# A recurrence whose TensorE matmuls take each 24-column moving operand twice (48 columns)

**Trace summary.** One profiled execution on the slowest core, in us unless ns is written; L12 is line 12 of the kernel. 1 busy time (PEld: TensorE's weight loads), 2 busy tenths in 40 slices (PEclk: granted clock), 3 DMA queues, 4 the chain that ended last, 5 costly groups with the idle time before them and its releaser, 6 DMA issues. The chain is left out here.

```text
span 6685.5 us, 348101 instructions
## 1 busy us (share of the span) xinstructions
PE 6175.3 (92%) x146092; PEld 4989.1 (75%) x146092; DVE 4767.4 (71%) x26672; ACT 2625.0 (39%) x11278; POOL 232.0 (3%) x1036
## 2 busy tenths in 40 slices
PE   5999999999999999999999999999996999999999
PEld 4888888888888888888888888888884555555555
DVE  6777777777777777777777777777775666556666
ACT  1444444444444444444444444444442333333333
POOL 0000000000000000000000000000000000000000
PEclk6656565555556555655555555655566999999999
DMA  2000000000000000000000000000002101010111
GB/s 67 10 17 10 17 20 11 17 11 17 10 20 10 17 10 17 10 17 20 11 17 10 17 10 20 10 17 10 17 10 72 32 33 36 33 36 26 39 39 35
DMA packets 65454, 143.33 MB, mean 21 GB/s; under 512 B 7440, under 2 KB 7440, under 8 KB 63888
## 3 DMA queue, kind: packets, MB, share of 16 engines
q1 hardware_dynamic: 63888, 120.88, 5.8%
HBM read 87.04 MB, written 33.82 MB: 18 GB/s over the span
## 5 line engine op out<-in xcount | busy, mean ns | idle before, releaser
L566 PEld LDWEIGHTS psum<-mem,w1m_hi 128*128 128x128 f16 x32768 | 1821.9, 103 | 467.6 <-DVE mem L404 438.1
L566 PE MATMUL psum<-mem,w1m_hi 128*128 128x24 bf16 x32768 | 1930.0, 181 | 204.8 <-DVE mem L404 178.4
L566 PEld LDWEIGHTS psum<-hid,w2t_hi 128*128 128x128 f16 x32768 | 1836.3, 103 | 349.6 <-DVE hid L514 341.9
L566 PE MATMUL psum<-hid,w2t_hi 128*128 128x24 bf16 x32768 | 1970.3, 181 | 104.1 <-DVE hid L514 41.3
L566 PE MATMUL psum<-hid,w2t_lo 128*128 128x24 bf16 x32768 | 1950.0, 180 | 0.2 <-issue 0.2
L566 PE MATMUL psum<-mem,w1m_lo 128*128 128x24 bf16 x32768 | 1909.2, 180 | 0.0
L566 PEld LDWEIGHTS psum<-hid,w2t_lo 128*128 128x128 f16 x32768 | 1859.8, 104 | 0.3 <-issue 0.3
L566 PEld LDWEIGHTS psum<-mem,w1m_lo 128*128 128x128 f16 x32768 | 1835.6, 103 | 0.0
L344 ACT ACTIVATE hid<-pre_sum 128x16 f32<-128x16 f32 x4096 | 805.1, 216 | 1045.3 <-DVE pre_sum L507 1023.7
L507 DVE TENSOR_REDUCE pre_sum<-psum 128x16 f32<-128x64 f32 x4096 | 816.4, 223 | 485.9 <-PE psum L566 482.8
L514 DVE TENSOR_TENSOR hid<-hid 128x16 f32<-128x16 f32 x8192 | 954.7, 171 | 0.0
(11 more groups left out here) (212 smaller groups left out, 7111.5 us busy)
## 6 DMA issues: line engine op xcount, KB each, us to landing
xa<-in_x SPq DMA_DIRECT2D x72, 256.0 KB, 4.2
rows_l<-x SPq DMA_DIRECT2D x9, 2048.0 KB, 9.8
xc<-in_x SPq DMA_DIRECT2D x68, 256.0 KB, 3.5
x<-xo SPq DMA_DIRECT2D x65, 256.0 KB, 2.9
xr<-x SPq DMA_DIRECT2D x64, 256.0 KB, 2.7
out<-o SPq DMA_DIRECT2D x64, 256.0 KB, 2.1
adj_sb<-in_adj SPq DMA_DIRECT2D x1, 4096.0 KB, 13.2
adj_m<-in_adj SPq DMA_DIRECT2D x1, 4096.0 KB, 22.0
```

The lines of the kernel that those rows point to most:

```text
L566: last = nc.tensor.matmul(banks[m // per][:, at:at + W], w[i][:, k, m * P:(m + 1) * P], parts[:, k, :, :], start=first and m % per == 0 an ...
```

**Old kernel.**

| what | value |
|---|---|
| time, median of 3 runs | 6686.61 us (6685.62 to 6687.15) |
| the profiled execution's own time | 6687.23 us |
| its span | 6685.5 us |
| TensorE matmuls: busy, share, count | 6175.3 us, 92%, 146092 |
| TensorE weight loads | 4989.1 us, 75%, 146092 |
| VectorE | 4767.4 us, 71% |
| ScalarE | 2625.0 us, 39% |
| four groups of L566 matmuls, 32768 each, mean of one | 180 to 181 ns |
| granted clock, mean of the span | 0.67 |
| granted clock, 300 to 1300 us / 3500 to 4500 us / 5400 to 6600 us | 0.58 / 0.57 / 0.99 |

**Computes.**

```python
# block 1, for each of 1024 tokens; memory is [8, 512]
def step(memory, token):
    h = concatenate([token, memory], -1)           # [8, 1024]
    h = gelu(h @ W1.T + b1)                         # [8, 1024]
    proposed = h @ W2.T + b2                        # [8, 512]
    g = sigmoid(proposed)
    memory = memory * (1.0 - g) + proposed * g
    return memory, memory
x = x + scan(step, zeros, relu(layernorm(x)))
# block 2
h = relu(layernorm(x))
x = x + attention(h, adj, W_lang, W_grav, W_V, W_O)
```

**Patch.** Both layers' matmuls get a moving operand with one more dimension of size 2 and stride zero, so that the same 24 columns stream twice, 48 in all. The result takes six slots instead of three. An output tile has eight slots in PSUM instead of four: slots 0 to 2 the first copy, 3 to 5 the second, 6 the input, 7 unused. The sums read slots 3 to 6, so they read four slots as before. Weights, the number of matmuls, their order, all waits and all other engines' instructions stay.

```diff
-SLOTS = PARTS + 1
+TWICE = 2
+SLOTS = TWICE * PARTS + 2
+FIRST = (TWICE - 1) * PARTS
+INPUT = TWICE * PARTS
...
-        y_ps = [b[:, 0:GT * SLOTS * B].rearrange("p (m s b) -> p m s b", s=SLOTS, b=B) for b in y_bank]
-        y_slots = psum[:, 2:6, 0:GT * SLOTS * B].rearrange("p g (m s b) -> p g m s b", s=SLOTS, b=B)[:, :, :, PARTS, :]
-        p_ps = [b[:, 0:KD // 2 * SLOTS * B].rearrange("p (m s b) -> p m s b", s=SLOTS, b=B) for b in p_bank]
+        y_ps = [b[:, 0:GT * SLOTS * B].rearrange("p (m s b) -> p m s b", s=SLOTS, b=B)[:, :, FIRST:INPUT + 1, :]
+                for b in y_bank]
+        y_slots = psum[:, 2:6, 0:GT * SLOTS * B].rearrange("p g (m s b) -> p g m s b", s=SLOTS, b=B)[:, :, :, INPUT, :]
+        p_ps = [b[:, 0:KD // 2 * SLOTS * B].rearrange("p (m s b) -> p m s b", s=SLOTS, b=B)[:, :, FIRST:INPUT + 1, :]
+                for b in p_bank]
...
-                W = PARTS * B
+                W = TWICE * PARTS * B
...
                         last = nc.tensor.matmul(banks[m // per][:, at:at + W], w[i][:, k, m * P:(m + 1) * P],
-                                                parts[:, k, :, :], start=first and m % per == 0 and i == 0,
+                                                parts[:, k, :, :].unsqueeze(1).to_broadcast([P, TWICE, PARTS, B]),
+                                                start=first and m % per == 0 and i == 0,
                                                 stop=True, skip_group_check=True)
```

**Estimate beforehand.** The recurrence, about 5,000 of 6,687 us, was taken as one chain, bounded inside a layer by TensorE's issue. Per step 0.076 us off and 0.02 back made 56 us off, about 11 us returned: 6642 us, range 6605 to 6760.

**After the run.** The kernel now needs 0.53% less time.

The time went from 6685.62 us (median of 5 runs, 6684.43 to 6687.15) to 6650.37 us (5 runs, 6647.85 to 6652.89): 35 us less, ratio 0.9947 with a 95% interval of 0.9932 to 0.9961. The kernel is faster by about half a per cent.

The account below looks back on a forecast made before the run.

Parts of the forecast that it names:

- Inside a layer the spacing of matmuls is 26 to 27 ns: Recurrence layers: starts 26 to 27 ns apart at 1.2 GHz; 48 columns take 20 ns at 2.4 GHz, 40 at 1.2.
- The change decides the clock: TensorE in the recurrence: 48 columns fill the array almost wholly at the low clock, so it rises from 0.58 and holds.
- The strongest rival: Recurrence: clock keeps falling, low step about 6.3 us, half the time low gives about 7310 us; slower by over 0.2%: 0.28.
- The high clock saves 0.076 us in the mean step: Recurrence step: 4.82 us at 1.2 GHz against 4.73 at 2.4; 0.09 us x 0.84, the part now low.
- the longer last matmuls of both layers: End of each layer in a recurrence step: doubled columns give back about 0.02 us, leaving 0.055 x 1024 = 56 us off.
- Falls of the clock after stalls: Stalls: the clock falls after them and recovers slowly, giving back about 11 us in all.

**Why the prediction came out, and which of its terms were off.**

The main cause of the measured gain is TensorE's clock. With the same 24 columns streamed twice (48) in both layers' matmuls it stayed at 2.4 GHz in the recurrence (granted clock 0.99 to 1.00 where it had been 0.57 to 0.58), and a usual step shrank from 4.82 to 4.77 us. Two runs show it. With the new PSUM layout but 24 columns the clock stayed at 0.58 and the ratio to the kernel before was 0.9998. With 24 columns and the old layout, but unused wide matmuls in TensorE's idle gaps, the clock rose to 0.95 and the time fell to 6642.76 us, a ratio of 0.9940 beside the change's 0.9947.

The forecast was 6642 us, 45 us less than the kernel before; measured were 6650.37 us, 35 us less. Step by step:

- *Inside a layer the spacing of matmuls is 26 to 27 ns, and 48 columns fit into it at 2.4 GHz.* Right: 25.2 ns at the high clock with 24 columns and with 48. At 1.2 GHz 24 columns have 26 to 27 ns and 48 columns took 40.0 ns, as forecast.
- *The change decides the clock: it will rise and hold.* It did, and everything hung on this step, but its reason stays open. It was inferred from estimates of how much of the time columns stream, and from five microseconds of the attention that held 1.00 with 3.08 us busy. Those 3.08 us are busy time and not time in which columns stream: the kernel before had windows in its recurrence that read 5.00 busy of 5 at 0.50. So that the clock held was partly luck. With only the first layer doubled it came and went (mean 0.93) and the kernel took 6781.11 us, 1.5% more than before; with only the second, 6763.56 us.
- *The strongest rival: the clock falls after each rise, and a low step takes about 1.5 us more.* This was a real outcome half a change away. The price was never measured: no step without a stall ran low with both layers doubled. With one layer doubled, half of the added columns, a step with a low stretch took mostly 0.4 to 0.8 us more; the seven stalled steps of the full change, low for some 3 to 6 us each, took 0.8 us more than before on average.
- *The high clock saves 0.076 us in the mean step, and the longer last matmuls of both layers give back 0.02; 56 us in all.* Mis-sized. The usual steps saved 0.043 us, 44 us in all. The doubled columns cost 0.03 us a step and not 0.02 (4.77 us with 48 columns, 4.74 with 24 columns and the wide matmuls). The saving had been read off one pair of copies 4.73 us apart, the shortest of all 1023 distances: 3 were 4.73, 29 were 4.74 and 33 were 4.75.
- *Falls of the clock after stalls give back about 11 us.* Too much. Both kernels have seven stalled steps, in which TensorE stands still for some microseconds: they went from 54.1 us together to 60.0, 5.9 us. One more step became 6.01 us long, 1.2 us over a usual one, with the clock at 1.00. As this term and the saving before it were both put too high, their errors partly cancelled.

The Trainium skill, "TensorE: Matmul & The Clock Gate", table in "Why this matters for your kernels", asks for a continuously busy TensorE to get the high clock, and names padding M as one remedy for thin matmuls, whose clock otherwise goes up and down. By the first the kernel before should have had the high clock in this stretch, where its matmuls read busy throughout and the granted clock was 0.50 (window, length, busy and count, granted clock, DMA, GB/s):

```profile
3010.00:3015.00 5.00, 5.00 (x143) 0.50 0.39 108
3015.00:3020.00 5.00, 5.00 (x149) 0.50 0.01 3
```

The measurement decides: busy in the profile did not bring the high clock here. The doubled columns are padding of a kind. In both layers they held the clock, in one layer they did not (mean 0.93 and 0.91).

**What to carry to other kernels.**

A matmul's busy share does not tell how much the array has to stream: read the granted clock of the stretch beside the spacing of the starts. Where small matmuls are spaced by issue and the clock sits at 1.2 GHz, more columns per matmul can be nearly free at 2.4 GHz and still pay, but only if the clock then holds; doubling the columns in one of two layers cost 1.2 to 1.5% here, and doubling them in both gained 0.5%. Whether a smaller padding of both would do was not tried. Work put into TensorE's idle gaps raised the clock as well, without lengthening the chain's own matmuls (6642.76 us), but in the steps left without it the clock fell again, and then it stuck out of the gaps. What both give is only what the chain waits for on TensorE, here 0.05 to 0.08 us of a 4.82 us step.

**What the runs showed of the hardware.**

The spacing of weight load and 24-column matmul changes little with the clock: 26 to 27 ns at 1.2 GHz, 25.2 ns at 2.4 GHz. Doubling the clock of an engine that reads 92% busy was therefore worth under 2% of a step (4.82 to 4.74 us).

The time does not follow the mean granted clock. With the first layer alone doubled the mean was 0.93 against 0.58 and the kernel was 99 us slower: the low stretches, though few, ran the doubled layer with 40 ns a matmul instead of 26 to 27, and 210 of 1016 steps became mostly 0.5 to 0.8 us longer.
